# Turning x0 to its sample-major form with VectorE's 32x32 transposes instead of TensorE transposes

## The chip, the cores and the metric

The kernel runs on one core of a Trainium2 chip. The metric is the time of one execution on the device in microseconds (us), as the median of several runs. Before the change it is 690.41 us (3 runs, 689.55 to 690.54).

## The reference

A recommendation tower for B = 512 samples. Each sample looks up M = 40 rows of D = 16 numbers in 40 tables; together they are x0, of shape (512, 40, 16). Three layers of a "compressed interaction network" follow, with H = 128 outputs each, and a small MLP on top.

```python
x = x0                                   # (b, 40, 16)
outputs = []
for k in (k0, k1, k2):                   # k0 (128,40,40), k1 and k2 (128,128,40)
    x = jnp.einsum('bhd,bmd,ohm->bod', x, x0, k)
    outputs.append(jnp.sum(x, axis=-1))
z = jnp.concatenate(outputs, axis=1)     # (512, 384)
h = jnp.concatenate([z, dense_ctx], axis=1)
h = jnp.maximum(h @ W_top1 + b_top1, 0.0)
h = jnp.maximum(h @ W_top2 + b_top2, 0.0)
y = h @ W_top3                           # (512, 1)
```

All of it is float32.

## The kernel before

**Tiling.** The samples are taken in G = 16 groups of GB = 32. A group has COLS = 32 x 16 = 512 columns (sample, d). It falls into DG = 4 tiles of 128 columns, which are 8 samples each.

**x0 in two forms.** GpSimd gathers the table rows of group g+2 and later (line 723). SP's `scatter` lays them field-major into x0_t: 40 partitions (fields), 512 columns, in one of two slots (g % 2). `replicate` copies these rows to partitions 40 to 79, 80 to 119 and 120 to 127, so that `load_second` and `load_first` can read shifted windows of 120 partitions. For groups 0 and 1 the x0_t slot is written otherwise: TensorE picks the rows with selector matrices (`pick_x0`), and ScalarE copies all 128 partitions out (`x0_out`, semaphore x0_copied). The second, sample-major form is x0_g: partition = column within the tile of 128, free axis = the 40 fields; four groups (GR = 4) of four tiles. Its entries are used as per-partition scalars. SP's `lay_blocks` also copies x0_g into the block-diagonal tile `blocks`, with eight DMAs a group.

**Layer 1** of a group: seven products `second * first` on VectorE (`product`, line 517), each followed by a matmul of TensorE with `pairs` into ps_x1 (`pair_matmul`, line 305).

**Layer 2** is the bulk. x1 of a tile (128 rows h, 128 columns) is multiplied with k1, laid out as 40 x 128 columns, in NB = 10 banks of 512 columns (4 fields x 128 outputs). A bank takes three matmuls (lines 322 to 324), hi x hi, hi x lo and lo x hi of values split into two parts. So a group has NQ = 40 banks. Bank q is written into ps_y[q % 5]. TensorE's `bank` waits until the reader of bank q - 5 is done (mac_done or scaled_ready).

**Readers of the banks.** READERS assigns banks: within tiles 0 and 2 the order is S V S V S V S V S V, within tiles 1 and 3 it is S V S S V S S V S V. A "V" bank is read by VectorE (`macs`): four multiply-adds of 128 x 128, each with one field's column of x0_g as scalar, into `sums` (line 487). In tile 0 these are banks 1, 3, 5, 7 and 9; in tile 1 they are 11, 14, 17 and 19. An "S" bank is read by ScalarE (`scale_bank`, line 590): the first two of a tile go into `sums`, the others into `scaled`, from which GpSimd adds them into `sums` (line 754). After a tile's banks VectorE reduces the eight partial sums to x2_k (`reduce_x2`, line 496), at bank 6 of the next tile.

**Layer 3** is put off: for each tile a "gram" matmul of x2_k with `blocks` (line 333, into ps_tail), which ScalarE copies out two banks later (line 632), and for each half of the samples one series of 40 matmuls (`layer3`, line 353), in group 8 (TURN = HALF = 8) from bank 13 on for the first half, and at the end for the second. The MLP of the first half runs in group 9 (TURN + 1).

**Order of the work.** Everything is written out by hand: each engine has one instruction list, and the loops `for g in range(G): for q in range(NQ)` place every helper beside a bank number. PROD_Q and PAIR_Q place products and pair matmuls of the next group (products from bank 15 on), GRAM the gram matmuls (usually at banks 3, 13, 23 and 34; in group 8 at 3 and 10).

**What the change touches.** In each group g < 15 TensorE makes x0_g of group g+1 with `x0_blocks` (line 346): four transposes of 40 x 128 through the identity matrix into ps_tail, behind bank X0B_Q[g], which is 8, and 12 for group 9. ScalarE copies the result to x0_g with `x0g_out` (line 605), behind its own turn at bank X0B_Q[g] + 2. ps_tail is shared with the gram matmuls; so `x0_blocks` waits for the gram copies before it, and `gram_block` waits for the x0_g copy. VectorE, ScalarE and SP's `lay_blocks` wait for x0g_ready. `x0_blocks` waits for the scattered rows only (x0m_in), not for the replicated ones (x0r_in).

Of the kernel before, what the change touches and what calls it, by code (L numbers as in the profile page):

```python
# [5 lines left out]
B, M, D, H = 512, 40, 16, 128  # L6
P = 128
GB = 32
G = B // GB
KB = P // D  # L10
DG = GB // KB
COLS = GB * D
NT = G * DG

SH = 3
# [3 lines left out]
MB = COLS // H  # L19
# [13 lines left out]
NV, NS, NADD = V_AT[DG], S_AT[DG], ADD_AT[DG]  # L33
# [2 lines left out]
HT = NT // 2  # L36
HB = B // 2

SLOTS = 4
PR = 4  # L40
XR = 2
# [3 lines left out]
GR = 4  # L45
# [12 lines left out]
REDUCE_Q = 6  # L58

TURN = HALF  # L60
X0B_Q = [12 if g == TURN + 1 else 8 for g in range(G)]
GRAM = [((3, DG * g - 2), (13, DG * g - 1), (23, DG * g), (34, DG * g + 1)) for g in range(G)]
GRAM[0] = ((23, 0), (34, 1))
GRAM[TURN] = ((3, HT - 2), (10, HT - 1))
# [8 lines left out]
ND = 16  # L73
O1, O2 = F1 // P, F2 // P
GM = M + 1
GW = KB * GM

F32 = mybir.dt.float32
# [7 lines left out]
def build(nc, ids, base, table, dense_t, k0a, k0b, k1, k2, w1, w1d, b1, w2, b2, w3, ident_in, mask_in, select_in, out):  # L86
    with ExitStack() as ctx:
        def sb(name, shape, dt=F32):
            return ctx.enter_context(nc.sbuf_tensor(name, shape, dt))
# [13 lines left out]
        b2_sb = sb("b2_sb", [P, O2])  # L103
        ident = sb("ident", [P, P])
        mask = sb("mask", [P, KB])
        dense_sb = sb("dense_sb", [ND, B])

        ids_sb = sb("ids_sb", [ROWS, G * TG], I32)
        base_sb = sb("base_sb", [ROWS, 1], I32)
# [2 lines left out]
        x0_t = sb("x0_t", [EXT, 2, COLS])  # L112
# [2 lines left out]
        prod = sb("prod", [ROWS, PR, COLS])  # L115
        x1_hi = sb("x1_hi", [H, XR, COLS], F32R)
        x1_lo = sb("x1_lo", [H, XR, COLS], F32R)
        x0_g = sb("x0_g", [P, GR * DG, M])
        scaled = sb("scaled", [P, SR, COLS])
        sums = sb("sums", [P, NJ, 2 * MB, H])  # L120
        x2_k = sb("x2_k", [P, X2R, H])
# [4 lines left out]
        z2_sb = sb("z2_sb", [H, HB])  # L126
        h1_sb = sb("h1_sb", [P, O1, HB])
        h2_sb = sb("h2_sb", [P, O2, HB])
        y_sb = sb("y_sb", [1, B])
        k1_stage = gram[:].rearrange("h m b -> h (m b)")[:, 0:M * H]  # L130
        selectors = sums[:, NJ - 1].rearrange("p s o -> p (s o)")[0:ROWS, 0:SELW]
        pairs_b = scaled[:].rearrange("p a c -> p (a c)")[0:ROWS, 0:NPAIR * H]
# [3 lines left out]
        ps_y, ps_x1, ps_tail, ps_z = ps[0:YR], ps[YR], ps[YR + 1], ps[YR + 2]  # L136
# [62 lines left out]
        def _(sp):  # L199
            def scatter(g):  # L200
                sp.wait_ge(gathered[g % 2], 16 * TG * (g // 2 + 1))
                sp.wait_ge(x0g_full, g - 1)
                sp.wait_ge(prod_ready, (g - 1) * NPAIR)
                for j in range(SH):
                    n = -(-(GB - j) // SH)
                    sp.dma_start(x0_runs[0:M, g % 2, j::SH, :],
                                 row_runs[j * M:(j + 1) * M, g % 2, 0:n, :]).then_inc(x0m_in, 16)
# [26 lines left out]
                                 x0_t[M - NPAIR * j:2 * M - NPAIR * j, L % 2, :]).then_inc(first_in, 16)  # L234

            def lay_blocks(g):
                sp.wait_ge(x0g_ready, g + 1)
                if g < 2:
                    sp.wait_ge(blocks_init, 1)
                else:  # L240
                    sp.wait_ge(gram_full, (g - 1) * DG)
                k0 = g % GR * DG
                for i in range(KB):
                    own = slice(i * D, (i + 1) * D)
                    sp.dma_start(blocks[own, g % 2, :, i * GM:i * GM + M],
                                 x0_g[own, k0:k0 + DG, :]).then_inc(blocks_in[g % 2], 16)

            def store_y(h):
                sp.wait_ge(y_ready, h + 1)
# [36 lines left out]
        def _(pe):  # L286
# [36 lines left out]
                pe.matmul(y[:], hi, k1_lo[:, ks], start=False, stop=False)  # L323
                pe.matmul(y[:], lo, k1_hi[:, ks], start=False, stop=True).then_inc(full, 1)  # L324

            def gram_block(n, x0_groups):
                g, k = n // DG, n % DG
                pe.wait_ge(x2_ready, n + 1)
                pe.wait_ge(blocks_in[g % 2], 16 * KB * (g // 2 + 1))
                pe.wait_ge(x0g_ready, x0_groups)  # L330
                if n:
                    pe.wait_ge(gram_ready, n)
                pe.matmul(ps_tail[:, 0:GW], x2_k[:, n % X2R, :], blocks[:, g % 2, k, :],  # L333
                          start=True, stop=True).then_inc(gram_full, 1)

            def x0_blocks(g, grams):
                if g < 2:
                    pe.wait_ge(x0_copied, g + 1)
                else:
                    pe.wait_ge(x0m_in, 16 * SH * (g - 1))  # L340
                if g:
                    pe.wait_ge(x0g_ready, g)
                if grams:
                    pe.wait_ge(gram_ready, grams)
                for k in range(DG):
                    ins = pe.transpose(ps_tail[:, k * M:(k + 1) * M], x0_t[0:M, g % 2, k * P:(k + 1) * P], ident[0:M, 0:M])  # L346
                ins.then_inc(x0g_full, 1)

            def layer3(h, m0, m1):
# [49 lines left out]
                                    start=(i == 0), stop=(i == O2 - 1))  # L399
                ins.then_inc(y_full, 1)  # L400

            grams = 0
            pe.wait_ge(k1h_ready, 1)
            for _ in range(WARM_UP):
                pe.matmul(ps_y[YR - 1][:], k1_hi[:, 0:H], k1_hi[:, 0:COLS], start=True, stop=True)  # L405
# [7 lines left out]
            pe.wait_ge(first_copied, 1)  # L413
            for t in range(NPAIR):
                if t == PICKED:
                    x0_blocks(0, 0)
                pair_matmul(0, t)
            for g in range(G):
                x0_groups = g + 1
                for q in range(NQ):  # L420
                    bank(g, q)
                    if g == 0 and q == PICK_Q:
                        pick_x0(1, ps_z)
                    if g + 1 < G and q in PAIR_Q:
                        pair_matmul(g + 1, PAIR_Q.index(q))
                    if g + 1 < G and q == X0B_Q[g]:
                        x0_blocks(g + 1, grams)
                        x0_groups = g + 2
                    for at, n in GRAM[g]:
                        if at == q:  # L430
                            gram_block(n, x0_groups)
                            grams = n + 1
                    if g == TURN and 0 <= q - LAYER3_Q < LAYER3_STEPS:
                        if q == LAYER3_Q:
                            pe.wait_ge(late_in, 16 * 8)
                        a = q - LAYER3_Q
                        layer3(0, a * M // LAYER3_STEPS, (a + 1) * M // LAYER3_STEPS)
                    if g == TURN + 1:
                        for o in range(O1):
                            if q == MLP1_Q[o // 2][o % 2]:  # L440
                                mlp1(0, o)
                        if q in MLP2_Q:
                            mlp2(0, MLP2_Q.index(q))
                        if q == MLP3_Q:
                            mlp3(0, O2)
            gram_block(NT - 2, G)
            for o in range(O1):
                if o == 1:
                    pe.wait_ge(mac_done, G * NV * MB)
# [1 line left out]
                mlp1_dense(1, o, ps_h1[o][:, 0:HB])  # L451
            for o in range(O1):
                mlp1_z0(1, o, ps_h1[o][:, 0:HB])
            gram_block(NT - 1, G)
            pe.wait_ge(y_ready, 1)
            layer3(1, 0, M)
            for o in range(O1):
# [17 lines left out]
        def _(dve):  # L475
# [14 lines left out]
            def reduce_x2(n):  # L490
                g, j = n // DG, n % DG
                dve.wait_ge(mac_done, (g * NV + V_AT[j + 1]) * MB)
                dve.wait_ge(pool_added, g * NADD + ADD_AT[j + 1])
                if n >= X2R:
                    dve.wait_ge(gram_full, n - X2R + 1)
                dve.tensor_reduce(x2_k[:, n % X2R, :], sums[:, n % NJ].rearrange("p s o -> p o s"),  # L496
                                  AX.X, ALU.add).then_inc(x2_ready, 1)

            def product(L, t):
# [14 lines left out]
                elif L:  # L514
# [2 lines left out]
                dve.tensor_tensor(prod[:, t % PR, :], src, ps_z[0:ROWS, :] if L in IN_PSUM else first[:],  # L517
                                  ALU.mult).then_inc(prod_ready, 1)

            def x1_low(L):  # L520
                dve.wait_ge(x1h_ready, L + 1)
                dve.tensor_tensor(x1_lo[:, L % XR, :], ps_x1[:], x1_hi[:, L % XR, :].bitcast(F32),  # L522
                                  ALU.subtract).then_inc(x1l_ready, 1)
# [24 lines left out]
            x1_low(0)  # L548
            z0_sum(0)
            for g in range(G):  # L550
                dve.wait_ge(x0g_ready, g + 1)
                for q in range(NQ):
                    if OWNER[q] == "V":
                        macs(g, q)
                    if g + 1 < G and q in PROD_Q:
                        product(g + 1, PROD_Q.index(q))
                    if q % NB == REDUCE_Q and g * DG + q // NB > 0:
                        reduce_x2(g * DG + q // NB - 1)
                    if g + 1 < G and q == X1_LOW_Q:
                        x1_low(g + 1)  # L560
                    if g + 1 < G and q == Z0_Q:
                        z0_sum(g + 1)
# [12 lines left out]
        def _(act):  # L575
# [19 lines left out]
                act.wait_ge(x0_picked, g + 1)  # L595
                act.activation(x0_t[:, g, :], src[:], ACT.Copy).then_inc(x0_copied, 1)

            def x0g_out(g):
                act.wait_ge(x0g_full, g + 1)
                if g >= GR:  # L600
                    act.wait_ge(mac_done, (g - GR + 1) * NV * MB)
                    act.wait_ge(scaled_ready, (g - GR + 1) * NS)
                    act.wait_ge(blocks_in[g % 2], 16 * KB * (g // 2 - 1))
                k0 = g % GR * DG
                act.activation(x0_g[:, k0:k0 + DG, :].rearrange("p k m -> p (k m)"), ps_tail[:, 0:DG * M],  # L605
                               ACT.Copy).then_inc(x0g_ready, 1)

            def first_out(L):
# [60 lines left out]
            x0_out(0, ps_y[0])  # L669
            act.wait_ge(first_picked, 1)  # L670
            act.activation(first[:], ps_x1[0:ROWS, :], ACT.Copy).then_inc(first_copied, 1)
            x0g_out(0)
            x1_high(0)
            act.wait_ge(pairs_ready, 1)
            for g in range(G):
                act.wait_ge(x0g_ready, g + 1)
                for q in range(NQ):
                    if OWNER[q] == "S":
                        scale_bank(g, q)
                    if g == 0 and q == PICK_Q + 1:  # L680
                        x0_out(1, ps_z)
                    if g + 1 < G and q == X0B_Q[g] + 2:
                        x0g_out(g + 1)
                    for at, n in GRAM[g]:
                        if at + 2 == q:
                            gram_out(n)
# [129 lines left out]
```

## Time and profile before

| | |
|---|---|
| median of 3 runs | 690.41 us |
| time of the profiled execution | 692.44 us |
| its span | 690.5 us |
| granted TensorE clock, mean | 0.998 |
| TensorE busy | 662.9 us, 96% |
| VectorE busy | 529.8 us, 77% |
| ScalarE busy | 444.3 us, 64% |
| GpSimd busy | 466.5 us, 68% |

The span is the stretch that the profiler records; the execution's own time includes some 2 us around it. Engines are named PE (TensorE's matmuls), PEld (TensorE's weight loads, which overlap its matmuls), DVE (VectorE), ACT (ScalarE), POOL (GpSimd) and SP. L322 is line 322 of the kernel. Matmuls are pipelined, so their durations are longer than the distance from one to the next. A bracket at the end of a timeline line says how long the engine was idle before it, and who released it.

### The profile page before, as it was taken

The page shows a single profiled execution, that of the slowest core. Times are in us where ns is not written, and L with a number is a line of the kernel's source. Part 1 is how long each engine was busy: PE and PEld are TensorE (multiplying, and loading weights), DVE is VectorE, ACT ScalarE, POOL GpSimd, SP SyncE. Part 2 cuts the span into 40 slices and gives each one's busy share as a digit, 9 for nine tenths or more (in the row PEclk, how much of TensorE's full clock was granted, in tenths as well). Part 3 has the DMA queues.
Part 4 walks back from the last instruction along what each step waited for, and adds up shares of the span by engine and source line. Part 5 has one row for each costly group of instructions (what it writes and reads, how often), then busy time and mean ns, then how long its engine had stood idle before and what let it go on. Part 6 is the DMA issues. An engine that isn't in the chain of part 4 may idle for free.

```text
span 690.5 us, 10305 instructions
## 1 busy us (share of the span) xinstructions
PE 662.9 (96%) x2645; PEld 489.1 (71%) x2645; DVE 529.8 (77%) x1376; ACT 444.3 (64%) x1537; POOL 466.5 (68%) x406
## 2 busy tenths in 40 slices
PE   0899999999999999999999999999999999999998
PEld 0566777777777767676677776777777776767776
DVE  2469898888898989898755567888889898989910
ACT  1266867777677868585743555777767786858801
POOL 5778787878787868787653465686878685535600
PEclk9999999999999999999999999999999999999999
DMA  7222236432312232222213002223131212210000
GB/s 235 49 74 64 85 82 220 122 90 49 91 44 58 58 73 67 52 75 60 81 49 90 2 17 51 74 51 90 49 91 44 69 47 63 73 34 2 0 1 0
DMA packets 54762, 45.20 MB, mean 65 GB/s; under 512 B 35129, under 2 KB 37809, under 8 KB 54449
## 3 DMA queue, kind: packets, MB, share of 16 engines
q1 hardware_dynamic: 48659, 39.75, 20.8%
q0 software_dynamic: 5632, 1.33, 2.2%
q10 hardware_dynamic: 414, 3.48, 1.5%
q8 instruction: 21, 0.34, 0.2%
q14 instruction: 36, 0.29, 0.1%
HBM read 9.31 MB, written 0.00 MB: 13 GB/s over the span
## 4 chain that ended last, share of the span: by engine, by line
PE 94%; DMA 2%; DVE 2%; ACT 1%; issue 0%; ACTq 0%; DVEq 0%
PE ps_y L322 22%; PE ps_y L323 22%; PE ps_y L324 21%; PE ps_x L305 13%; PE ps_tail L333 5%; PE ps_z L353 5%; DMA gram<-k 2%; PE ps_tail L346 1%; ACT k_hi L668 1%; PE ps_y L405 1%; DVE prod L517 1%; PE ps_y L467 1%; PE ps_z L391 1%; DVE k_lo L532 0%; PE ps_y L364 0%
## 5 line engine op out<-in xcount | busy, mean ns | idle before, releaser
L487 DVE SCALAR_TENSOR_TENSOR sums<-ps_y,x_g,sums 128x128 f32<-128x128 f32 x1152 | 319.9, 346 | 106.0 <-PE ps_y L324 96.8
L754 POOL TENSOR_TENSOR sums<-sums,scaled 128x512 f32<-128x512 f32 x224 | 289.7, 1293 | 141.5 <-ACT scaled L590 128.4
L590 ACT ACTIVATE scaled<-ps_y,x_g 128x128 f32<-128x128 f32 x896 | 254.0, 387 | 105.4 <-PE ps_y L324 105.4
L322 PE MATMUL ps_y<-k_hi,x_hi 128*128 128x512 f32 x640 | 315.2, 492 | 1.4 <-DVE x_lo L522 1.4
L323 PE MATMUL ps_y<-k_lo,x_hi 128*128 128x512 f32 x640 | 253.6, 396 | 0.0
L324 PE MATMUL ps_y<-k_hi,x_lo 128*128 128x512 f32 x640 | 252.1, 394 | 0.0
L723 POOL DMA_INDIRECT rows_in<-table,idx x176 | 175.9, 1000 | 43.7 <-issue 35.6
L590 ACT ACTIVATE sums<-ps_y,x_g 128x128 f32<-128x128 f32 x512 | 146.6, 372 | 78.1 <-PE ps_y L324 76.9
L322 PEld LDWEIGHTS ps_y<-k_hi,x_hi 128*128 128x128 f32 x640 | 120.2, 188 | 53.4 <-issue 20.5
L323 PEld LDWEIGHTS ps_y<-k_lo,x_hi 128*128 128x128 f32 x640 | 120.6, 188 | 48.4 <-issue 22.9
L324 PEld LDWEIGHTS ps_y<-k_hi,x_lo 128*128 128x128 f32 x640 | 120.5, 188 | 29.5
L496 DVE TENSOR_REDUCE x_k<-sums 128x128 f32<-128x1024 f32 x64 | 127.9, 1998 | 1.5 <-issue 1.5
L305 PE MATMUL ps_x<-prod,pairs 120*128 120x512 f32 x224 | 114.3, 593 | 0.1
L517 DVE TENSOR_TENSOR prod<-second,ps_z 120x512 f32<-120x512 f32 x91 | 62.4, 685 | 0.0
L305 PEld LDWEIGHTS ps_x<-prod,pairs 120*128 120x128 f32 x224 | 42.0, 189 | 12.4 <-DVE prod L517 3.0
L333 PE MATMUL ps_tail<-blocks,x_k 128*128 128x328 f32 x128 | 45.9, 439 | 1.6 <-ACT x_g L605 1.6
L353 PE MATMUL ps_z<-gram,k_sb 128*128 128x256 f32 x160 | 39.2, 380 | 1.6 <-ACT gram L632 1.6
L353 PEld LDWEIGHTS ps_z<-gram,k_sb 128*128 128x128 f32 x160 | 30.1, 189 | 10.3 <-issue 5.9
L632 ACT ACTIVATE gram<-ps_tail 128x328 f32<-128x328 f32 x64 | 30.1, 471 | 5.8 <-PE ps_tail L333 5.8
L333 PEld LDWEIGHTS ps_tail<-blocks,x_k 128*128 128x128 f32 x128 | 24.1, 190 | 8.0 <-issue 2.3
L405 PE MATMUL ps_y<-k_hi 128*128 128x512 f32 x9 | 4.2, 647 | 20.4 <-ACT k_hi L668 20.4
L567 DVE TENSOR_SCALAR h_sb<-ps_y,b_sb 128x256 f32<-128x256 f32 x2 | 1.0, 484 | 23.5 <-PE ps_y L374 23.5
(69 smaller groups left out, 163.9 us busy)
## 6 DMA issues: line engine op xcount, KB each, us to landing
second<-x_t SPq DMA_DIRECT2D x108, 240.0 KB, 3.3
first<-x_t SPq DMA_DIRECT2D x45, 80.0 KB
rows_in<-table,idx POOLq DMA_INDIRECT x176, 2.4
gram<-k ACTq DMA_DIRECT2D x1, 2560.0 KB, 14.1
k_sb<-k SPq DMA_DIRECT2D x1, 2560.0 KB, 10.2
x_t<-x_t SPq DMA_DIRECT2D x28, 80.0 KB
blocks<-x_g SPq DMA_DIRECT2D x128, 10.0 KB
x_t<-rows_in SPq DMA_DIRECT2D x28, 27.5 KB
```

The costliest lines, as they stand in the source:

```text
L305: pe.matmul(ps_x1[:], pairs[:, t * H:(t + 1) * H], prod[:, t % PR, :], start=(t == 0), stop=(t == NPAIR - 1)).then_inc(pair_mm, 1)
L322: pe.matmul(y[:], hi, k1_hi[:, ks], start=True, stop=False)
L323: pe.matmul(y[:], hi, k1_lo[:, ks], start=False, stop=False)
L324: pe.matmul(y[:], lo, k1_hi[:, ks], start=False, stop=True).then_inc(full, 1)
L333: pe.matmul(ps_tail[:, 0:GW], x2_k[:, n % X2R, :], blocks[:, g % 2, k, :], start=True, stop=True).then_inc(gram_full, 1)
L353: ins = pe.matmul(ps_z[:, 0:HB], k2_sb[:, m * H:(m + 1) * H], gram[:, m, :], start=(m == 0), stop=(m == M - 1))
L487: dve.scalar_tensor_tensor(out=acc, in0=y, scalar=s, in1=acc, op0=ALU.mult, op1=ALU.add).then_inc(mac_done, 1)
L496: dve.tensor_reduce(x2_k[:, n % X2R, :], sums[:, n % NJ].rearrange("p s o -> p o s"), AX.X, ALU.add).then_inc(x2_ready, 1)
L517: dve.tensor_tensor(prod[:, t % PR, :], src, ps_z[0:ROWS, :] if L in IN_PSUM else first[:], ALU.mult).then_inc(prod_ready, 1)
L590: ins = act.activation(dst[:, i * H:(i + 1) * H], ps_y[q % YR][:, i * H:(i + 1) * H], ACT.Copy, scale=x0_g[:, g % GR * DG + j, n * MB + i: ...
L723: pool.indirect_dma_start(rows_in[0:n, g % 2, t * D:(t + 1) * D], None, table, bass.IndirectOffsetOnAxis(ap=idx[0:n, c:c + 1], axis=0)).th ...
L754: pool.tensor_tensor(dst, dst, scaled[:, add % SR, :], ALU.add).then_inc(pool_added, 1)
```

## The change

The four TensorE transposes and ScalarE's copy remain for group 0 only. For groups 1 to 15 VectorE runs `x0_turn(g + 1)` when it comes to bank 8 of group g, that is behind its work on bank 7 and ahead of that on bank 9. It makes eight transposes: for each half of 32 fields (partitions 0 to 31, then 32 to 63 of x0_t) and each quarter i of the 128 partitions of x0_g, one instruction that turns four 32x32 blocks, one for each tile. As the second half reaches over the 40 fields, x0_g gets 64 columns a tile instead of 40 (XW); columns 40 to 63 are not used. The second half reads partitions that `replicate` writes, so `x0_turn` waits for x0r_in too. ps_tail is no longer shared: `gram_block` waits for group 0's copy alone, and group 9's X0B_Q of 12 goes away, all turns being at bank 8. `scatter` waits for the turn of the group whose slot it overwrites. To make room, y_sb moves into partition 32 of the tile that holds the dense features.

```diff
-X0B_Q = [12 if g == TURN + 1 else 8 for g in range(G)]
+X0G_Q = 8
+XW = 2 * QUAD        # QUAD = 32
+NQD = P // QUAD
+TURNS = 2 * NQD
-        dense_sb = sb("dense_sb", [ND, B])
+        dense_y = sb("dense_y", [2 * QUAD, B])
+        dense_sb, y_sb = dense_y[0:ND], dense_y[QUAD:QUAD + 1]
-        x0_g = sb("x0_g", [P, GR * DG, M])
+        x0_g = sb("x0_g", [P, GR * DG, XW])
@@ SP, scatter
-                sp.wait_ge(x0g_full, g - 1)
+                if g == 2:
+                    sp.wait_ge(x0g_full, 1)
+                sp.wait_ge(x0g_ready, 1 + (g - 2) * TURNS)
@@ SP, lay_blocks
-                sp.wait_ge(x0g_ready, g + 1)
+                sp.wait_ge(x0g_ready, 1 + g * TURNS)
...
-                                 x0_g[own, k0:k0 + DG, :]).then_inc(blocks_in[g % 2], 16)
+                                 x0_g[own, k0:k0 + DG, 0:M]).then_inc(blocks_in[g % 2], 16)
@@ TensorE, gram_block
-                pe.wait_ge(x0g_ready, x0_groups)
+                pe.wait_ge(x0g_ready, 1)
@@ TensorE, the loop over banks
-                    if g + 1 < G and q == X0B_Q[g]:
-                        x0_blocks(g + 1, grams)
-                        x0_groups = g + 2
@@ VectorE
+            def x0_turn(g):
+                if g == 1:
+                    dve.wait_ge(x0_copied, 2)
+                else:
+                    dve.wait_ge(x0m_in, 16 * SH * (g - 1))
+                    dve.wait_ge(x0r_in, 16 * SH * (g - 1))
+                if g >= GR:
+                    dve.wait_ge(mac_done, (g - GR + 1) * NV * MB)
+                    dve.wait_ge(scaled_ready, (g - GR + 1) * NS)
+                    dve.wait_ge(blocks_in[g % 2], 16 * KB * (g // 2 - 1))
+                k0 = g % GR * DG
+                for half in range(2):
+                    rows = slice(half * QUAD, (half + 1) * QUAD)
+                    for i in range(NQD):
+                        src = x0_t[rows, g % 2, :].rearrange("m (k i c) -> m k i c", k=DG, c=QUAD)[:, :, i, :]
+                        dst = x0_g[i * QUAD:(i + 1) * QUAD, k0:k0 + DG, half * QUAD:(half + 1) * QUAD]
+                        dve.transpose(dst, src).then_inc(x0g_ready, 1)
@@ VectorE, the loop over banks, behind reduce_x2
+                    if g + 1 < G and q == X0G_Q:
+                        x0_turn(g + 1)
@@ ScalarE, the loop over banks
-                    if g + 1 < G and q == X0B_Q[g] + 2:
-                        x0g_out(g + 1)
```

## Rows read from the trace of the kernel before

**Rows 1.** The page, first table: busy us (share of the span) x instructions.
```profile
PE 662.9 (96%) x2645; PEld 489.1 (71%) x2645; DVE 529.8 (77%) x1376; ACT 444.3 (64%) x1537; POOL 466.5 (68%) x406
```
**Rows 2.** Windows: stretch, length, each engine's busy time; group 3's transposes to group 4's.
```profile
155.80:192.60 36.80, 36.80 (x147) 26.96 (x146) 32.18 (x86) 27.01 (x95) 28.97 (x25) 1.00 0.26 66
```
**Rows 3.** Timeline, weight loads round the transposes of group 3: start, length in us.
```profile
154.78 0.19 PEld L322 LDWEIGHTS ps_y<-k_hi,x_hi 128*128 128x128 f32 x1
...
155.79 0.32 PEld L346 LDWEIGHTS ps_tail<-ident,x_t 40*128 40x128 f32 x4 [0.36 <-issue]
...
156.74 0.19 PEld L322 LDWEIGHTS ps_y<-k_hi,x_hi 128*128 128x128 f32 x1
```
**Rows 4.** Timeline of VectorE in group 3: reduction, banks 7 and 9, bank 14.
```profile
154.84 1.99 DVE L496 TENSOR_REDUCE x_k<-sums 128x128 f32<-128x1024 f32 x1
156.75 2.15 DVE L487 SCALAR_TENSOR_TENSOR sums<-ps_y,x_g,sums 128x128 f32<-128x128 f32 x8
...
161.22 1.13 DVE L487 SCALAR_TENSOR_TENSOR sums<-ps_y,x_g,sums 128x128 f32<-128x128 f32 x4 [0.98 <-PE ps_y L324]
```
**Rows 5.** Timeline, weight loads of banks 12, 13, 14 and 15 of group 3.
```profile
158.14 0.19 PEld L322 LDWEIGHTS ps_y<-k_hi,x_hi 128*128 128x128 f32 x1
...
158.84 0.19 PEld L322 LDWEIGHTS ps_y<-k_hi,x_hi 128*128 128x128 f32 x1
...
160.04 0.19 PEld L322 LDWEIGHTS ps_y<-k_hi,x_hi 128*128 128x128 f32 x1
...
160.80 0.19 PEld L322 LDWEIGHTS ps_y<-k_hi,x_hi 128*128 128x128 f32 x1
```
**Rows 6.** Timeline of the last group: VectorE late, and the loads of two banks.
```profile
632.01 2.14 DVE L487 SCALAR_TENSOR_TENSOR sums<-ps_y,x_g,sums 128x128 f32<-128x128 f32 x8
...
633.17 0.19 PEld L322 LDWEIGHTS ps_y<-k_hi,x_hi 128*128 128x128 f32 x1 [0.42 <-DVE sums L487]
...
633.74 0.19 PEld L322 LDWEIGHTS ps_y<-k_hi,x_hi 128*128 128x128 f32 x1
```
**Rows 7.** Groups of VectorE: count | busy us, mean ns of one | idle before.
```profile
L487 DVE SCALAR_TENSOR_TENSOR sums<-ps_y,x_g,sums 128x128 f32<-128x128 f32 x1152 | 319.9, 346 | 106.0 <-PE ps_y L324 96.8 <-ACT sums L590 9.1
L496 DVE TENSOR_REDUCE x_k<-sums 128x128 f32<-128x1024 f32 x64 | 127.9, 1998 | 1.5 <-issue 1.5
...
L517 DVE TENSOR_TENSOR prod<-second,ps_z 120x512 f32<-120x512 f32 x91 | 62.4, 685 | 0.0
...
L539 DVE COPY blocks<-mask 128x64 f32<-128x64 f32 x1 | 0.2, 226 | 8.0 <-DMA mask<-mask_in 8.0
```
**Rows 8.** Timeline of group 8 from bank 7's reader to layer 3.
```profile
340.82 2.17 DVE L487 SCALAR_TENSOR_TENSOR sums<-ps_y,x_g,sums 128x128 f32<-128x128 f32 x8
...
340.83 0.19 PEld L322 LDWEIGHTS ps_y<-k_hi,x_hi 128*128 128x128 f32 x1
...
342.98 0.32 ACT L605 ACTIVATE x_g<-ps_tail 128x160 f32<-128x160 f32 x1
343.52 0.30 PEld L333 LDWEIGHTS ps_tail<-blocks,x_k 128*128 128x128 f32 x2 [2.04 <-issue]
...
345.79 1.14 ACT L590 ACTIVATE sums<-ps_y,x_g 128x128 f32<-128x128 f32 x4 [2.49 <-PE ps_y L324]
...
347.38 0.30 PEld L353 LDWEIGHTS ps_z<-gram,k_sb 128*128 128x128 f32 x2 [1.36 <-issue]
```
**Rows 9.** Timeline of group 0: VectorE's bank 7, and the load of bank 15.
```profile
45.33 1.13 DVE L487 SCALAR_TENSOR_TENSOR sums<-ps_y,x_g,sums 128x128 f32<-128x128 f32 x4 [0.28 <-PE ps_y L324]
...
50.36 0.19 PEld L322 LDWEIGHTS ps_y<-k_hi,x_hi 128*128 128x128 f32 x1
```
**Rows 10.** Timeline of group 9: VectorE's bank 9, and the load of bank 14.
```profile
402.09 1.13 DVE L487 SCALAR_TENSOR_TENSOR sums<-ps_y,x_g,sums 128x128 f32<-128x128 f32 x4 [0.83 <-PE ps_y L324]
...
407.16 0.19 PEld L322 LDWEIGHTS ps_y<-k_hi,x_hi 128*128 128x128 f32 x1
```
**Rows 11.** Timeline of SP's queue, group 2: the load behind the replicating DMAs.
```profile
119.43 0.83 SPq L224 DMA_DIRECT2D second<-x_t  x1
```

More of the change, by code:

```diff
@@ L37 @@
 HB = B // 2
+QUAD = 32
 SLOTS = 4
@@ L128, in build @@
         h2_sb = sb("h2_sb", [P, O2, HB])
-        y_sb = sb("y_sb", [1, B])
         k1_stage = gram[:].rearrange("h m b -> h (m b)")[:, 0:M * H]
@@ L324, in bank, with gram_block @@
                 pe.matmul(y[:], lo, k1_hi[:, ks], start=False, stop=True).then_inc(full, 1)
-            def gram_block(n, x0_groups):
+            def gram_block(n):
                 g, k = n // DG, n % DG
@@ L334, in gram_block, with x0_blocks @@
                           start=True, stop=True).then_inc(gram_full, 1)
[L336 to L344, printed above, removed]
+            def x0_blocks():
+                pe.wait_ge(x0_copied, 1)
                 for k in range(DG):
-                    ins = pe.transpose(ps_tail[:, k * M:(k + 1) * M], x0_t[0:M, g % 2, k * P:(k + 1) * P], ident[0:M, 0:M])
+                    ins = pe.transpose(ps_tail[:, k * M:(k + 1) * M], x0_t[0:M, 0, k * P:(k + 1) * P], ident[0:M, 0:M])
                 ins.then_inc(x0g_full, 1)
@@ L400, in mlp3 @@
                 ins.then_inc(y_full, 1)
-            grams = 0
             pe.wait_ge(k1h_ready, 1)
@@ L415, in _ @@
                 if t == PICKED:
-                    x0_blocks(0, 0)
+                    x0_blocks()
                 pair_matmul(0, t)
             for g in range(G):
-                x0_groups = g + 1
                 for q in range(NQ):
@@ L425, in _ @@
                         pair_matmul(g + 1, PAIR_Q.index(q))
-                    if g + 1 < G and q == X0B_Q[g]:
-                        x0_blocks(g + 1, grams)
-                        x0_groups = g + 2
                     for at, n in GRAM[g]:
                         if at == q:
-                            gram_block(n, x0_groups)
-                            grams = n + 1
+                            gram_block(n)
                     if g == TURN and 0 <= q - LAYER3_Q < LAYER3_STEPS:
@@ L445, in _ @@
                             mlp3(0, O2)
-            gram_block(NT - 2, G)
+            gram_block(NT - 2)
             for o in range(O1):
@@ L453, in _ @@
                 mlp1_z0(1, o, ps_h1[o][:, 0:HB])
-            gram_block(NT - 1, G)
+            gram_block(NT - 1)
             pe.wait_ge(y_ready, 1)
@@ L550, in _ @@
             for g in range(G):
-                dve.wait_ge(x0g_ready, g + 1)
+                dve.wait_ge(x0g_ready, 1 + g * TURNS)
                 for q in range(NQ):
@@ L596, in x0_out, with x0g_out @@
                 act.activation(x0_t[:, g, :], src[:], ACT.Copy).then_inc(x0_copied, 1)
[L598 to L605, printed above, removed]
+            def x0g_out():
+                act.wait_ge(x0g_full, 1)
+                act.activation(x0_g[:, 0:DG, 0:M], ps_tail[:, 0:DG * M].rearrange("p (k m) -> p k m", k=DG),
                                ACT.Copy).then_inc(x0g_ready, 1)
@@ L671, in _ @@
             act.activation(first[:], ps_x1[0:ROWS, :], ACT.Copy).then_inc(first_copied, 1)
-            x0g_out(0)
+            x0g_out()
             x1_high(0)
@@ L675, in _ @@
             for g in range(G):
-                act.wait_ge(x0g_ready, g + 1)
+                act.wait_ge(x0g_ready, 1 + g * TURNS)
                 for q in range(NQ):
```

## The prediction, made before the changed kernel ran

> **What bounds the kernel now.** The first table of the page gives TensorE 662.9 of 690.5 us, VectorE 529.8 [rows 1]. The windows view, cut from one set of transposes to the next, says the same inside group 3: in 36.80 us TensorE is busy for all 36.80, VectorE for 32.18 [rows 2]. So a microsecond taken off TensorE's list is a microsecond of the span, unless TensorE then has to wait; and VectorE has 4.6 us free per group, but not in one place. Where it is free is read from the timelines. TensorE writes bank q of a group into ps_y[q % 5], so it may load the weights of bank q+5 only when the reader of bank q is done. I therefore put the timeline of VectorE beside that of the weight loads.
>
> In group 3 (all times in us from the span's start) VectorE reduces x2 until 154.84 + 1.99 = 156.83, is late by it, and then does banks 7 and 9 in one row of eight multiply-adds, 156.75 for 2.15 [rows 4]. One takes 0.346 [rows 7], so they start (2.15 - 0.346)/7 = 0.258 apart; the four of bank 7 end at 156.75 + 3 x 0.258 + 0.346 = 157.87, those of bank 9 at 158.90. At 161.22 VectorE has waited 0.98 for TensorE: its lateness is gone by bank 14 [rows 4]. TensorE loads for bank 12 (which needs bank 7) at 158.14 and for bank 14 (which needs bank 9) at 160.04 [rows 5]. The spare time is only 0.27 and 1.14.
>
> **What is removed.** Per turned group four TensorE transposes. The weight loads of banks 8 and 10 lie 156.74 - 154.78 = 1.96 apart with the transposes between, where two banks take 1.40 (0.70 each, as from 158.14 to 158.84): they cost 0.56 [rows 3, 5]. For 15 groups that is 8.4 us of TensorE. ScalarE's copy (0.32 long [rows 8]) is beside TensorE's work except in group 8, below. The stores, loads and block DMAs are the same in number; SP's new waits (the copy of two groups before) were met some 30 us earlier, so no queue moves by them.
>
> **What is added.** Eight VectorE transposes in one row between bank 7 and bank 9, each of 4 x 32 = 128 columns on 32 partitions. Behind them wait bank 9 and 11 on VectorE and, through the ring of five, banks 14 and 16 of TensorE. No transpose stands in the trace. The nearest rows are a copy of 64 columns at 226 ns and a product of 512 at 685 [rows 7]: 1.02 ns a column, so 292 ns for 128. Neighbours in the trace overlap by 0.346 - 0.258 = 0.09 us, but all of them start at the same partition; the eight transposes change the quarter of partitions that they write from one to the next. I take no overlap: T = 8 x 0.292 = 2.34 us. The ends: with the overlap 8 x 0.206 = 1.65; with nothing but the columns 8 x 0.131 = 1.05; at the rate of the reduction, which takes 1998 ns for 1024 columns [rows 7], that is 1.95 ns each, with the same 0.16 of fixed time, 8 x 0.405 = 3.24.
>
> The Trainium skill ("VectorE: DVE Perf Modes", section "Two Vector instructions with no wait between them") says that an instruction starting in another 32-partition quadrant than its forerunner is held until all earlier Vector instructions are finished, which is the case of no overlap; no row here shows it. The same page ("The three transpose paths") has 311 ns for a 128x128 bf16 VectorE transpose; the sum below by that figure, as an estimate, would be +12.0 instead of +9.9.
>
> The added waits: the second four transposes read partitions 32 to 63 of x0_t, of which 40 to 63 are written by the replicating DMAs, so VectorE now waits for them as well. SP's next load, which waits for the same DMAs, goes out at 119.43 in group 2, the group with the late weight loads [rows 11]; VectorE comes to the turn there at 157.87 - 36.8 = 121.0. 1.6 us of cover in the worst group, so nothing.
>
> **How TensorE stops, ordinary groups.** What a stop costs can be read in the last group, where VectorE is late in the same way. Eight multiply-adds start at 632.01, the fourth ends at 632.01 + 1.12 = 633.13, the waiting weight load starts at 633.17 (0.04 later) and the next bank's load at 633.74 (0.57 later) [rows 6]. Now group 3 with the turn: it starts 0.09 before bank 7 ends, 157.78, and ends at 157.78 + T; bank 9 ends 1.13 later (four in a row, as at 161.22 [rows 4]), 158.91 + T; bank 15's weight load follows at 158.91 + T + 0.04 + 0.57 = 159.52 + T. Before it was at 160.80 [rows 5]. The net shift, the 0.56 gained already in it, is T - 1.28 = +1.06. Bank 16 needs bank 11, done by 161.25 + 4 x 0.26 = 162.3, and wants to load at 162.56: no further stop. After that VectorE again waits for bank 14, as at 161.22, and the rest of the group is as before. Groups 1 to 7 and 10 to 14 have this pattern: 12 x 1.06 = +12.7.
>
> **The other groups.** Group 0 has neither the reduction at bank 6 nor a gram at 13: bank 7 starts at 45.33 [rows 9] and ends at 46.46, the turn at 46.37 + 2.34 = 48.71, bank 9 at 49.84, bank 15 loads at 50.45, before at 50.36: +0.1. Group 8 gains. There the gram matmul at bank 10 waits for the copy of ScalarE, which ends at 343.30 [rows 8]; its weight load at 343.52 had been idle for 2.04. This wait falls away. Late next is the gram copy ahead of layer 3, which stands behind ScalarE's bank 12: layer 3 loads 347.38 - 345.79 = 1.59 after that bank's start [rows 8]. Without the wait and the transposes bank 10 loads at 340.83 - 0.56 = 340.27 [rows 8], the gram 0.70 later, bank 11 another 0.50 and bank 12 another 0.76 later (the steps of rows 5: 158.84 + 0.70 to 160.04 and 160.04 to 160.80), 342.23; ScalarE starts on it 1.1 later (a 0.23 lead of the load, twice 0.234, 0.40 for the last matmul), 343.33, and layer 3 loads at 344.92: 2.46 earlier. Bank 7 ends at 340.82 + 1.12 = 341.94 [rows 8], so bank 9 at 342.98 + T = 345.32, bank 14 is wanted at 344.92 + 0.32: 0.1 lost. Together -2.3. Group 9: TensorE has the transposes behind bank 12 and dense layers at bank 13; bank 9 ended at 402.09 + 1.13 = 403.2, with the turn before it at most 405.6, and bank 14 loads at 407.16 - 0.56 = 406.6 [rows 10]: covered, so -0.56. The last group has no turn.
>
> **Sum.** 12.7 + 0.1 - 2.3 - 0.56 = +9.9 us. On the profiled execution that is 692.44 + 9.9 = 702.3; that execution was 2.0 above the median of the runs, 690.41, so I forecast 700.3.
>
> **Rivals.** In T the sum is 12 (T - 1.28) and some -3.5, so it passes zero at T near 1.57, or 0.197 us a transpose.
> (B) The transposes overlap like the multiply-adds. For it: every pair of VectorE neighbours in the trace does; against: none changes partitions. T = 1.65: 12 x 0.37 - 0.56 - 2.46 - 0.56 = +0.9, 691.3.
> (C) Other side: the turn fits into the ring's slack. With only the columns to pay, T = 1.05: 12 x (-0.23) - 3.6 = -6.3, 684.1. Against it: even the 64-column copy takes 226 ns, so the fixed part would have to vanish wholly; it decides from 0.197 us downwards. The removal alone, with nothing in its place, would still lose some of it, because bank 12 would wait for bank 7 (157.87 against a wish for 157.58).
> (D) The transposes are slow, at the reduction's 0.405 us each: T = 3.24, 12 x 1.96 + 1.0 - 1.4 - 0.56 = +22.5, 713. For it: a 32x32 turn has to be filled before it empties, and strided reading doubles a column's price; against: the columns here are runs of 32.
> (E) VectorE waits for the replicating DMAs at each turn: it would need them 12 us later in ordinary groups and 1.6 in group 2. A microsecond of lateness in one group is a microsecond. The change does do what it says: the instructions leave TensorE's list in any case.
>
> **Chances.** Forecast (0.26 to 0.34 us a transpose, T 2.1 to 2.7) 0.63, own range 696.5 to 706; B 0.12; C 0.08; D 0.15; E 0.02. The predicted time is 700.3; the range takes B's upper part and D in, 690.5 to 713. What a measurement can tell from no change is 0.2%, 1.4 us. C and a part of B fall below, so faster 0.11; most of B is the same, 0.10; slower 0.79.
>
> **What would show it.** In the profile after: windows from turn to turn of 37.9 us instead of 36.8, TensorE below full in them, at 14 of each ordinary group a weight load of L322's kind idle for over a microsecond and released by VectorE's multiply-adds; eight transposes in a row of about 2.3 us behind bank 7 without overlap; group 8 shorter by over 2 us from bank 10 to layer 3; group 9 shorter by half a microsecond. The forecast is wrong if the row takes under 1.6 us, if bank 14 isn't the one that waits, or if VectorE stands idle ahead of the transposes for a DMA.

## The result and the profile after

The changed kernel takes 705.73 us (median of 4 runs, 705.16 to 705.89) against 690.12 us beside it: ratio 1.0224, 95% interval 1.0207 to 1.0240, slower by 15.6 us. Repeated on another occasion beside the kernel before (below) it was 704.69 against 690.42, ratio 1.0208 (1.0189 to 1.0228). The forecast was 700.3, +9.9. Some executions have a mean granted TensorE clock of 0.998 instead of 1.000 and are longer (among thirteen of the kernel before, the two such took 692.73 and 692.78 us), so a median of few executions can be a microsecond or so off, and the lengths of groups in the traces are the safer measure.

The first table of the page of the changed kernel, the engines' shares of the chain that ended last, the group of the new transposes (count | busy us, mean ns of one | idle before), and the row of the waits in which TensorE's weight loads (PEld) stand for VectorE's multiply-adds (us in total, times, longest), of the changed kernel and then of the kernel before:

```profile
PE 658.1 (94%) x2585; PEld 481.1 (68%) x2585; DVE 566.0 (80%) x1496; ACT 442.2 (63%) x1522; POOL 466.5 (66%) x406
...
PE 80%; DVE 11%; issue 5%; DMA 2%; ACT 1%; POOL 0%; ACTq 0%; DVEq 0%; POOLq 0%
...
L529 DVE STREAM_TRANSPOSE x_g<-x_t 32x128 f32<-32x128 f32 x120 | 36.1, 301 | 3.3
```
```profile
PEld ps_y L328 <- DVE sums L480: 31.5, 28, 2.0
```
```profile
PEld ps_y L322 <- DVE sums L487: 0.8, 2, 0.4
```

Beside [rows 1]: TensorE is busy for 4.8 us less, VectorE for 36.2 us more, and VectorE's share of the chain has risen from 2% to 11%. TensorE's weight loads now stand 28 times for VectorE's multiply-adds, 31.5 us in all: at bank 14 of groups 0 to 8 and 10 to 14, at bank 12 of the ordinary groups and of the last, and at bank 32 of the last. Before there were two such waits, 0.8 us in all, at banks 12 and 32 of the last group. No row has VectorE standing for a DMA ahead of the transposes.

One ordinary group, from the turn in group 3 to that in group 4 (length; then busy time of PE, PEld, DVE, ACT, POOL with the number of instructions; then the granted clock, the share of the DMA engines and GB/s):

```profile
160.10:198.34 38.24, 36.77 (x143) 26.57 (x142) 34.54 (x95) 26.83 (x95) 28.93 (x26) 1.00 0.25 63
```

It answers to [rows 2]: 38.24 us for 36.8, and TensorE is idle for 1.47 of them. VectorE at 34.54 would still fit into the group; it isn't full, it is late in one place. That place is in the timeline of VectorE in group 3 (start, length), which answers to [rows 4]:

```profile
157.14 2.02 DVE L489 TENSOR_REDUCE x_k<-sums 128x128 f32<-128x1024 f32 x1
...
159.06 1.12 DVE L480 SCALAR_TENSOR_TENSOR sums<-ps_y,x_g,sums 128x128 f32<-128x128 f32 x4
...
160.10 2.63 DVE L529 STREAM_TRANSPOSE x_g<-x_t 32x128 f32<-32x128 f32 x8
...
162.76 3.31 DVE L480 SCALAR_TENSOR_TENSOR sums<-ps_y,x_g,sums 128x128 f32<-128x128 f32 x12
```

and in the weight loads of the same stretch, banks 11 to 15 with the gram's between (only the first load of each bank is shown), which answer to [rows 5]:

```profile
159.17 0.19 PEld L328 LDWEIGHTS ps_y<-k_hi,x_hi 128*128 128x128 f32 x1
160.24 0.19 PEld L328 LDWEIGHTS ps_y<-k_hi,x_hi 128*128 128x128 f32 x1 [0.42 <-DVE sums L480]
160.82 0.19 PEld L328 LDWEIGHTS ps_y<-k_hi,x_hi 128*128 128x128 f32 x1
161.51 0.42 PEld L339 LDWEIGHTS ps_tail<-blocks,x_k 128*128 128x128 f32 x2
163.93 0.19 PEld L328 LDWEIGHTS ps_y<-k_hi,x_hi 128*128 128x128 f32 x1 [1.99 <-DVE sums L480]
164.51 0.19 PEld L328 LDWEIGHTS ps_y<-k_hi,x_hi 128*128 128x128 f32 x1
```

The reader is to see two stops. Bank 12 waits for bank 7, which VectorE finishes at 159.06 + 1.12 = 160.18; its load goes at 160.24. This stop comes from the reduction ahead of bank 7 and is there without any turn too (no_turn, below). Bank 14 waits for bank 9, whose four multiply-adds stand behind the eight transposes: they start at 162.76, end some 1.13 later at 163.89, and the load goes at 163.93. Bank 15's load follows 0.58 behind.

Group 8, the gram matmul at bank 10, layer 3 behind bank 13, and bank 14, answers to [rows 8]:

```profile
350.40 0.39 PEld L339 LDWEIGHTS ps_tail<-blocks,x_k 128*128 128x128 f32 x2
...
354.34 0.30 PEld L352 LDWEIGHTS ps_z<-gram,k_sb 128*128 128x128 f32 x2 [1.36 <-issue]
355.14 0.19 PEld L328 LDWEIGHTS ps_y<-k_hi,x_hi 128*128 128x128 f32 x1 [0.50 <-DVE sums L480]
```

The gram's load has no idle time before it where it had 2.04; layer 3 still waits 1.36 for the gram copy, as before; bank 14 then waits 0.50 for VectorE.

By the first weight load of each group, groups 1 to 7 and 10 to 14 take 38.24 instead of 36.82 us, 12 x 1.42 = +17.0; group 0 36.85 for 36.45, +0.4; group 8 54.00 for 56.09, -2.1; group 9 50.39 for 50.97, -0.6. Together +14.8, taken without rounding from the first load of group 0 to that of the last group.

### The profile page after: what moved, and what is told of

Its sections match the earlier page's. It is cut to its first block, busy times and chain, and to the rows that moved or that the text cites. A ratio compares the mean times of both kernels' runs of the same rounds, so it can differ in the third digit from the quotient of the medians.

```text
span 703.2 us, 10278 instructions
## 1 busy us (share of the span) xinstructions
PE 658.1 (94%) x2585; PEld 481.1 (68%) x2585; DVE 566.0 (80%) x1496; ACT 442.2 (63%) x1522; POOL 466.5 (66%) x406
## 3 DMA queue, kind: packets, MB, share of 16 engines
q0 software_dynamic: 5632, 1.33, 1.9%
## 4 chain that ended last, share of the span: by engine, by line
PE 80%; DVE 11%; issue 5%; DMA 2%; ACT 1%; POOL 0%; ACTq 0%; DVEq 0%; POOLq 0%
PE ps_y L328 18%; PE ps_y L329 18%; PE ps_y L330 18%; PE ps_x L311 13%; DVE sums L480 6%; PE ps_z L352 5%; PE ps_tail L339 4%; DVE x_g L529 3%; DMA gram<-k 2%; DVE x_k L489 1%; ACT k_hi L676 1%; PE ps_y L403 1%; DVE prod L510 0%; PE ps_y L460 0%; PE ps_z L390 0%
## 5 line engine op out<-in xcount | busy, mean ns | idle before, releaser
L328 PEld LDWEIGHTS ps_y<-k_hi,x_hi 128*128 128x128 f32 x640 | 120.2, 188 | 82.6 <-DVE sums L480 31.5
L529 DVE STREAM_TRANSPOSE x_g<-x_t 32x128 f32<-32x128 f32 x120 | 36.1, 301 | 3.3
L352 PEld LDWEIGHTS ps_z<-gram,k_sb 128*128 128x128 f32 x160 | 30.1, 189 | 10.3 <-issue 5.9
## 6 DMA issues: line engine op xcount, KB each, us to landing
gram<-k ACTq DMA_DIRECT2D x1, 2560.0 KB, 14.3
```

The lines of the kernel that those rows point to most:

```text
L328: pe.matmul(y[:], hi, k1_hi[:, ks], start=True, stop=False)
L352: ins = pe.matmul(ps_z[:, 0:HB], k2_sb[:, m * H:(m + 1) * H], gram[:, m, :], start=(m == 0), stop=(m == M - 1))
```

## The experiments

**The changed kernel once more.**

> The changed kernel once more beside the kernel before on one chip. The groups of its trace sum to +12.7 us over the trace of before (12 groups at 38.24 instead of 36.83 us), the medians to +15.6. If the trace tells the whole, the pair on one chip differs by about 12.7 (ratio 1.018); if something outside the profiled execution costs time, by 15 to 16 (ratio 1.022).

Measured: 704.69 against 690.42, +14.3 us, between the two expectations. The groups give +14.8, in this second trace too; the +12.7 of the expectation isn't their sum but the difference of the two profiled spans (703.2 and 690.5). It is smaller because the execution of before had lost 2 us outside the groups. Its first bank starts at 38.53 against 37.58 (over the twelve traces of this case this start lies anywhere from 36.97 to 38.53), and near its end TensorE's granted clock was 0.50 for some 3 us. Windows of before, then of after at the same place of the work:

```profile
657.00:658.00 1.00, 1.00 (x5) 0.64 (x4) 0.35 (x1) 0.00 (x0) 0.56 (x1) 0.92 0.00 0
658.00:659.00 1.00, 1.00 (x3) 0.76 (x3) 1.00 (x1) 0.00 (x0) 0.00 (x0) 0.50 0.00 0
...
660.00:661.00 1.00, 1.00 (x4) 0.82 (x3) 0.00 (x0) 0.00 (x0) 0.00 (x0) 0.50 0.00 0
```
```profile
672.00:673.00 1.00, 1.00 (x7) 0.87 (x6) 1.00 (x1) 0.00 (x0) 0.00 (x0) 1.00 0.02 8
```

From its last bank's load to the end the execution of before took 36.6 us (653.89 to 690.5), that of after 35.5 (667.72 to 703.2). So a sum made against one profiled execution carries such a microsecond with it; the groups' lengths don't.

**The removal alone.** `x0_turn` is not called; every group reads the slot of group 0, and the waits for the later slots go. The main lines of the edit:

```diff
-                    if g + 1 < G and q == X0G_Q:
-                        x0_turn(g + 1)
...
-                    s = x0_g[:, g % GR * DG + j, n * MB + i:n * MB + i + 1]
+                    s = x0_g[:, j, n * MB + i:n * MB + i + 1]
```

> The changed kernel without VectorE's transposes: x0 of group 0 is used as the scalars of all groups, so the output is another. It prices the removal alone. Theory (the ring of five banks decides; bank 12 then waits for VectorE's bank 7, which costs 0.23 of the 0.56 us gained in each ordinary group): 12 x -0.33 - 0.56 - 2.46 - 0.56 = -7.6 us against before. Rival (TensorE's list decides alone): 15 x -0.56 - 1.9 = -10.3.

Measured: 684.11 against 690.42, ratio 0.9915 (0.9888 to 0.9942), -6.3 us. Its ordinary groups take 36.50, which is 0.32 less than before and not 0.56 less. By its groups it is 7.3 us shorter, near the 7.6 expected; two of its four executions had a granted clock of 0.998 (685.18 and 685.92 us, the others 682.99 and 683.03). The wait of bank 12 is there in all twelve ordinary groups, 0.42 us each; the last group has two more:

```profile
PEld ps_y L327 <- DVE sums L479: 5.9, 14, 0.4
```

The rival (-10.3) falls. So the 8.4 us that the 15 groups' transposes took on TensorE were never worth 8.4.

**Half the turn.** Four transposes instead of eight; the unused half of x0_g is set to zero once, at the start. The main line:

```diff
-                for half in range(2):
+                for half in range(1):
```

> Only the first four transposes of a turn (fields 0 to 31; the other fields' scalars are zero, so the output is another). Theory: the period of an ordinary group moves with the turn's length T as T - 1.28; at 4 x 0.333 = 1.33 that is +0.05, the sum 12 x 0.05 - 0.56 - 2.46 - 0.56 = -3.0 us against before. Rival (the DMA wait or the place and not the length costs): near the changed kernel, +12.

Measured: 687.86, ratio 0.9961 (0.9946 to 0.9976), -2.6 us. The four transposes and what follows:

```profile
156.19 1.29 DVE L532 STREAM_TRANSPOSE x_g<-x_t 32x128 f32<-32x128 f32 x4
157.52 3.31 DVE L481 SCALAR_TENSOR_TENSOR sums<-ps_y,x_g,sums 128x128 f32<-128x128 f32 x12
```

Multiply-adds start 1.33 behind the start of the turn, where with eight they start 2.66 behind it. The groups take 36.90 us for 38.24: 1.33 us less work, 1.34 us less time. Between these two lengths the turn passes into the group one to one.

**TensorE's transposes put back beside VectorE's.** `x0_blocks` gets its group number and its waits back; nobody copies or reads what it writes. The main lines:

```diff
+                    if g + 1 < G and q == (12 if g == TURN + 1 else 8):
+                        x0_blocks(g + 1, grams)
```

> The changed kernel with TensorE's four transposes a group put back beside VectorE's, their result unread and uncopied. Theory (in ordinary groups bank 14 starts when VectorE's bank 9 is done, so TensorE's 0.56 us lies under that wait): only groups 8 and 9 pay it, +1.1 us over the changed kernel. Rival (TensorE's list still counts in full): 15 x 0.56 = +8.4 over the changed kernel.

Measured: 706.46, ratio 1.0232 (1.0209 to 1.0255), against 704.69 for the changed kernel measured beside it: +1.8, where +1.1 was expected. In the trace the ordinary groups take 38.21, no more than without them (38.24), and only groups 8 (54.22 for 54.00) and 9 (50.97 for 50.39) are longer; all groups together are +0.5. In the two traces the rest of the difference lies ahead of the first bank, which starts at 38.08 against 36.97. The rival's +8.4 falls. The loads of the gram and of bank 14 in group 3:

```profile
162.29 0.42 PEld L340 LDWEIGHTS ps_tail<-blocks,x_k 128*128 128x128 f32 x2
164.38 0.19 PEld L329 LDWEIGHTS ps_y<-k_hi,x_hi 128*128 128x128 f32 x1 [1.66 <-DVE sums L492]
```

The wait is 1.66 instead of 1.99; TensorE's extra work lies under it. So in an ordinary group of the changed kernel the transposes taken off TensorE gain nothing at all.

**Where the step of 0.333 comes from.** In the changed kernel the eight transposes start 0.333 us apart, (2.63 - 0.302)/7, and each lasts 0.302. Here are eight within one quarter of the partitions, written where nobody reads; group 0's x0 serves all groups, as in no_turn. The main lines:

```diff
-                        src = x0_t[rows, g % 2, :]...
-                        dst = x0_g[i * QUAD:(i + 1) * QUAD, k0:k0 + DG, half * QUAD:(half + 1) * QUAD]
...
+                        src = x0_t[0:QUAD, g % 2, :]...
+                        dst = x0_g[0:QUAD, (i + 1) * DG:(i + 2) * DG, half * QUAD:(half + 1) * QUAD]
```

> The changed kernel with the same eight VectorE transposes a group, but all of them read partitions 0 to 31 and write partitions 0 to 31, each to columns of its own that nobody reads; x0 of group 0 serves all groups, so the output is another. Theory (the transposes don't overlap because each starts in another quarter of the partitions): now they overlap like the multiply-adds, 0.215 apart, T = 1.7 us, the sum 12 x 0.44 - 0.53 - 2.46 - 0.56 = +1.7 us against before. Rival (a transpose never overlaps, it must empty first): T stays 2.63 and the time that of the changed kernel, +12.7.

Then the same with the four quarters written in turn (`dst = x0_g[i * QUAD:(i + 1) * QUAD, (i + 1) * DG:...]`):

> As one_quarter (all eight transposes read partitions 0 to 31, nobody reads the result, group 0's x0 serves all groups, so the output is another), but the four quarters are written in turn. Theory: the steps go back from 0.20 to 0.333 us, T = 2.6, ordinary groups to 38.2 us, the time to the changed kernel's. Rival (in one_quarter the short steps came from reading one quarter only): T stays 1.6 and the time that of before.

And the changed kernel with its loops swapped (`for i in range(NQD): for half in range(2):`):

> The changed kernel with the two loops of the turn swapped: the partitions written change with every second transpose instead of every one, the partitions read with every one instead of once. Theory (either change, of what is read or of what is written, keeps a transpose from starting under its forerunner): the turn stays at 2.63 us and the time at the changed kernel's. Rival (only a change of what is written holds it): four steps of 0.333 and four of 0.20 make T = 2.13, an ordinary group 0.5 us shorter, 6.5 us off the changed kernel.

Measured: one_quarter 690.42, ratio 1.0003 (0.9990 to 1.0017); write_moves 705.45, ratio 1.0210 (1.0186 to 1.0234); paired 705.71, ratio 1.0209 (1.0185 to 1.0234). The transposes of one_quarter (ns shortest/median/longest, then the timeline; below, the last rows of write_moves and paired stop at the edge of the window and show 6 and 8 of twelve multiply-adds, and only their starts are read):

```profile
L528 DVE STREAM_TRANSPOSE x_g<-x_t x120: 256/257/291, 47.0 to 597.9; 32x128 f32<-32x128 f32 x120
```
```profile
158.51 1.64 DVE L528 STREAM_TRANSPOSE x_g<-x_t 32x128 f32<-32x128 f32 x8
160.09 3.25 DVE L480 SCALAR_TENSOR_TENSOR sums<-ps_y,x_g,sums 128x128 f32<-128x128 f32 x12
```

of write_moves:

```profile
L528 DVE STREAM_TRANSPOSE x_g<-x_t x120: 289/302/306, 46.1 to 611.7; 32x128 f32<-32x128 f32 x120
```
```profile
160.83 2.62 DVE L528 STREAM_TRANSPOSE x_g<-x_t 32x128 f32<-32x128 f32 x8
163.49 1.64 DVE L480 SCALAR_TENSOR_TENSOR sums<-ps_y,x_g,sums 128x128 f32<-128x128 f32 x6
```

and of paired:

```profile
160.40 2.62 DVE L529 STREAM_TRANSPOSE x_g<-x_t 32x128 f32<-32x128 f32 x8
163.05 2.16 DVE L480 SCALAR_TENSOR_TENSOR sums<-ps_y,x_g,sums 128x128 f32<-128x128 f32 x8
```

Within one quarter a transpose starts (1.64 - 0.257)/7 = 0.198 us behind the one before, 0.06 ahead of its end, and the multiply-adds start before the last has ended. With the written quarter changing it takes 302 ns and the next starts 0.03 after its end: 2.66 us against 1.58 for the same eight. A change of what is read does it as well, since in paired every second transpose writes where its forerunner did, reads elsewhere, and is still no quicker. This is the rule of the Trainium skill ("VectorE: DVE Perf Modes", section "Two Vector instructions with no wait between them") that an instruction whose input or output starts in another quadrant (32 partitions) than before is held until all earlier ones have finished. These three runs agree with it, with 1.08 us for eight as its price. All three theories hold. Only one_quarter came out 1.6 us below its +1.7, because the steps were 0.198 and not the 0.215 taken from the multiply-adds: an ordinary group is longer by 0.28 us, where 0.44 was expected.

**The same eight transposes where VectorE was idle.**

```diff
-X0G_Q = 8
+TURN_AT = {24: (0, 2), 30: (2, 5), 32: (5, 8)}
-                    if g + 1 < G and q == X0G_Q:
-                        x0_turn(g + 1)
+                    if g + 1 < G and q in TURN_AT:
+                        x0_turn(g + 1, *TURN_AT[q])
@@ SP: lay_blocks(g + 1) behind the loads for group g + 2
```

> The eight transposes go where VectorE stood idle: two behind bank 24, three behind bank 30, three behind bank 32; SP lays the blocks behind the loads for the group after next, so that no queue waits for the later turn. Theory (only the burst ahead of bank 9 costs, VectorE's time as such is free): the price of the removal alone, about -7.6 to -7.0 us against before. Rival (VectorE's added 2.6 us a group cost wherever they stand): +5 or more.

Measured: 683.94 against 690.36, ratio 0.9908 (0.9891 to 0.9925), -6.4 us, the same as without any turn (-6.3). Its ordinary groups take 36.50 us, as those of no_turn, and all groups together are 7.4 us shorter than before, within the -7.6 to -7.0 expected; here too two of four executions had the lower mean clock. VectorE in group 3:

```profile
168.40 0.62 DVE L531 STREAM_TRANSPOSE x_g<-x_t 32x128 f32<-32x128 f32 x2
...
175.46 0.97 DVE L531 STREAM_TRANSPOSE x_g<-x_t 32x128 f32<-32x128 f32 x3
...
177.62 0.97 DVE L531 STREAM_TRANSPOSE x_g<-x_t 32x128 f32<-32x128 f32 x3
178.88 1.13 DVE L481 SCALAR_TENSOR_TENSOR sums<-ps_y,x_g,sums 128x128 f32<-128x128 f32 x4 [0.29 <-PE ps_y L331]
```

Even behind them VectorE waits 0.29 us for bank 34. The same 2.6 us of work a group cost 1.74 us in one place (38.24 - 36.50) and nothing in three. Whether a single block of eight would also be free at one of the later places was not run.

**The wait in group 8, taken out of the kernel before.**

```diff
-X0B_Q = [12 if g == TURN + 1 else 8 for g in range(G)]
+X0B_Q = [16 if g == TURN else 12 if g == TURN + 1 else 8 for g in range(G)]
```

> The kernel before with one number changed: in group 8 TensorE's transposes stand behind bank 16 instead of 8, so that the gram matmul at bank 10 no longer waits for ScalarE's copy of x0. Theory (this wait is where group 8 gained): 2.46 - 0.56 = 1.9 us faster than before. Rival (the wait only moves to layer 3's start): no difference.

Measured: 688.77 against 690.36, ratio 0.9978 (0.9968 to 0.9988), -1.6 us; in its trace group 8 takes 54.22 us for 56.09. The gram and layer 3:

```profile
340.27 0.38 PEld L333 LDWEIGHTS ps_tail<-blocks,x_k 128*128 128x128 f32 x2
...
344.21 0.30 PEld L353 LDWEIGHTS ps_z<-gram,k_sb 128*128 128x128 f32 x2 [1.36 <-issue]
```

So 1.87 of the 2.1 us that group 8 gained have nothing to do with which engine turns x0; they were to be had by one number.

**The reduction behind bank 7.** This edit stands on top of spread:

```diff
-                    if q % NB == REDUCE_Q and g * DG + q // NB > 0:
+                    if q % NB == (8 if q < NB and g != TURN else REDUCE_Q) and g * DG + q // NB > 0:
```

> As spread, and the reduction that stands ahead of bank 7 (at bank 6 of each group) goes behind it, to bank 8, except in group 8. Theory (what is left of the ring's stop, 0.24 us a group, comes from bank 7 being read late behind that reduction): ordinary groups go from 36.50 to 36.27 us and the last group loses 0.23 of its own, about -3 us against spread, 681. Rival (bank 9 then is the late one): no gain, as bank 14 stops for what bank 12 did.

Measured: 679.65 against 690.53, ratio 0.9833 (0.9814 to 0.9852), the fastest version. The ordinary groups take 36.25 (36.24 and 36.26 in turn), 0.25 less than spread, and the last group 29.81 for 30.04: -3.2 us by the traces, where -3 was expected. Between the medians it is 4.3; all five executions had a granted clock of 1.000 here and only two of four in spread, and those two, 682.18 and 683.40 us, lie 2.5 and 3.8 above this median. Weight loads that wait for the multiply-adds, and VectorE around the moved reduction:

```profile
PEld ps_y L329 <- DVE sums L481: 0.4, 1, 0.4
```
```profile
153.14 1.13 DVE L481 SCALAR_TENSOR_TENSOR sums<-ps_y,x_g,sums 128x128 f32<-128x128 f32 x4 [0.28 <-PE ps_y L331]
154.19 2.01 DVE L490 TENSOR_REDUCE x_k<-sums 128x128 f32<-128x1024 f32 x1
156.12 2.15 DVE L481 SCALAR_TENSOR_TENSOR sums<-ps_y,x_g,sums 128x128 f32<-128x128 f32 x8
```

One such wait is left of fourteen. It is the one at bank 32 of the last group. Now the ordinary groups are shorter than before by the whole 0.56 that the transposes took; moving the transposes alone gave 0.32 of it.

## Why the prediction was right in its mechanism and short in its size

- **The place of the stop.** Forecast: bank 14 of each ordinary group, for bank 9. So it is, with 1.99 us idle at 163.93.
- **The turn's length, the step that failed.** The prediction put a transpose at 292 ns, from the line through a copy and a product [rows 7], without overlap: T = 8 x 0.292 = 2.34. It is 302 ns, and the next starts 0.03 after its end and not at it, so that the multiply-adds come 2.66 behind the turn's start. The price of one was 10 ns short, and the gap of 30 ns was put at nothing. That "no overlap" was the right case is shown by one_quarter and write_moves. The term was 12 x 1.06 = 12.7; with T = 2.66 it is 12 x 1.38 = 16.6, measured 17.0.
- **The shift as T - 1.28.** Right for the three lengths run: +0.08 measured for T = 1.33 (+0.05), +0.28 for T = 1.58 (+0.30), +1.42 for 2.66 (+1.38). It has a floor: with T = 0, in no_turn, the group is 0.32 shorter and not 1.28, as bank 12 then sets the pace. What a stop costs had been read from the one group that already showed it [rows 6].
- **The removal.** 0.56 us on TensorE, of which 0.32 would have been left by bank 12's wait for bank 7; the wait was named with rival C, but without a price, and is measured in no_turn. In the kernel as changed it is covered by the stop at bank 14.
- **Group 0, 8, 9.** Forecast +0.1, -2.3, -0.56, measured +0.4, -2.1, -0.6; the first two carry the same 0.3 of T.
- **The replicating DMAs (rival E).** Forecast: no wait. None is in the trace, in group 2 neither; the 3.3 us idle in the transposes' row are 105 gaps of 0.03.
- **The sum.** +9.9 forecast, +14.3 and +15.6 measured, +14.8 by the groups. Nearly all of the difference is 14 groups times the 0.32 of T, 4.5. The forecast's own range, 696.5 to 706, holds both medians, one of them (705.73) by 0.3 only. Rival B (overlap, T = 1.65) was the right price for another kernel, one_quarter: +0.9 forecast, +0.1 measured. C's condition, a turn under 1.57 us, is met by half_turn (1.33), which is faster than before; D's 0.405 us a transpose isn't met (by its own terms, 0.16 + 0.25, it should have read 0.41).

## What to carry to other kernels

An engine that is idle for an eighth of the time, as VectorE was in an ordinary group [rows 2], can't take a block of new work anywhere: ask how many microseconds of lateness its ring of buffers forgives at that place, and cut the work to fit the idle stretches. Here the same eight instructions cost 1.74 us a group in one block behind a reduction and nothing in blocks of 2, 3 and 3. And once another engine's lateness sets the pace, work taken off the busiest engine is worth nothing (pe_kept), so look first at which wait ends last in the stretch concerned.

## What the runs showed of the hardware that was not expected

VectorE's 32x32 transpose of 32 partitions x 128 float32 columns takes 257 ns and can follow every 0.198 us when its neighbours read and write the same quarter of the partitions, and 302 ns every 0.333 us when either changes: 68% more. A TensorE weight load starts 0.04 to 0.06 us after the multiply-add that frees its bank has ended (163.93 behind 163.89, 160.24 behind 160.18). And in the profiled execution of the kernel before TensorE's granted clock was 0.50 (1.2 GHz, where it is 2.4 otherwise) for about 3 us near the end; TensorE was busy all through the eight microseconds ahead of it, 650 to 658. The changed kernel's was 1.00 in the same work. What caused it is left open.
